# A graph-network kernel: cross-partition maximum on TensorE, first attention loads ahead, row lookups moved, wide output matmuls

### What does this kernel compute?

```python
# layer 0
messages = h_fwd[src] * direction[:, 0:1] + h_rev[src] * direction[:, 1:2]
scores = leaky_relu(einsum('ef,hf->eh', messages, attn), 0.2)
exp_scores = exp(scores - scores.max(axis=0, keepdims=True))   # the maximum over all edges
norm = exp_scores / (segment_sum(exp_scores, dst)[dst] + 1e-10)
x = layernorm(x + segment_sum(messages * norm, dst))           # 4 heads of 64 features
# layer 1
m = x @ W_n2m.T; q, k, v from m; e = edge_attr @ W_edge.T @ We.T
alpha = sum(q[dst] * (k[src] + e)) * scale                     # softmax per target
out = segment_sum((v[src] + e) * softmax(alpha), dst)
x_r = m @ Wskip.T + bskip
beta = sigmoid(concat([out, x_r, out - x_r]) @ Wbeta.T)
x = layernorm(x + (beta * x_r + (1 - beta) * out) @ W_m2n.T)
```

### Which lines change?

The maximum over partitions becomes a transpose on PE, a reduction and a scaling of a diagonal on DVE, and a matmul with ones on PE that spreads the result. POOL issues 8 lookups at the end of the node stage, 49 beside the segment chunks as before and 8 behind them; the attention stage does 131 in place of 147, 3 or 4 in each of its first seven steps and then 2 or 3, where it did 4 in eight steps and then 3. The clearing of `s_rows` and `a_edge` moves to POOL at the start of the segment stage. The first four loads of each kind of the attention stage are issued by SyncE at the end of the segment stage, the target rows behind the wait for the stores of `touched`; the row buffers are those of `node_x` and `node_x1`. The output matmul is 256 columns wide, once for each 128 rows, in place of twice 128.

```diff
-        AHEAD = CH
+        EARLY = 8
+        AHEAD = EARLY + CH + 8
+        chunk_rows_sb = S("chunk_rows", [P, 2, U, G, D])
...
-            xin = SS("node_x", [P, U, G, D])
-            x1 = SS("node_x1", [P, U, G, D])
+            xin, x1 = chunk_rows_sb[:, 0], chunk_rows_sb[:, 1]
...   (node stage, DVE)
+                dve.wait_ge(max_turned, 1)
+                link(v.tensor_reduce(head_max[:], banks[0:H, 0, 0:P], X, ALU.max))
+                v.tensor_scalar(head_diag[:], ident[0:H, 0:H], head_max[:], None, ALU.mult).then_inc(diag_ready, 1)
                 dve.wait_ge(gmax_ready, 1)
-                v.tensor_tensor(wexp[:], wexp[:], spread(gmax[:], 1, [P, T, H]), ALU.subtract).then_inc(shifted, 1)
+                v.tensor_tensor(wexp[:], wexp[:], spread(banks[:, 1, 0:H], 1, [P, T, H]), ALU.subtract).then_inc(shifted, 1)
...   (node stage, POOL)
                 pool.wait_ge(placed, 16 * G * CH)
-                pool.wait_ge(max_ready, 1)
-                g.partition_all_reduce(gmax[:], smax[:], P, bass.bass_isa.ReduceOp.max).then_inc(gmax_ready, 1)
+                for k in range(EARLY):
+                    find(k, last_node)
...   (node stage, PE)
+                pe.wait_ge(max_ready, 1)
+                t.transpose(banks[0:H, 0, 0:P], smax[:], ident[:]).then_inc(max_turned, 1)
+                pe.wait_ge(power_set, 3)
+                pe.wait_ge(diag_ready, 1)
+                t.matmul(banks[:, 1, 0:H], ones[:], head_diag[:], start=True, stop=True).then_inc(gmax_ready, 1)
...   (segment stage, POOL)
+                g.memset(rows[:], 0.0).then_inc(zeroed, 1)
+                g.memset(edge[:], 0.0).then_inc(edge_set, 1)
+                pool.wait_ge(edge_set, 1)
+                g.memset(edge[:, :, :, R:R + 1], 1.0).then_inc(edge_set, 1)
...
                 unrolled(CH, (fetch, 0), (find_first, 0))
+                for k in range(EARLY + CH, AHEAD):
+                    find(k, last_node)
...   (segment stage, SyncE; load_* hold the loads that the attention stage had)
                 pipeline(sp, CH, (load_mask, 0), (keep, 4))
+                for c in range(U):
+                    load_source(sp, c, c)
+                sp.wait_ge(edge_set, 2)
+                for c in range(U):
+                    load_edge(sp, c, c)
+                    load_mask_rows(sp, c, c)
                 for s in range(U):
                     sp.wait_ge(stored[s], 16 * len(range(s, CH, U)))
+                for c in range(U):
+                    load_target(sp, c, c)
...   (segment stage, DVE)
-                v.memset(rows[:], 0.0).then_inc(zeroed, 1)
...   (attention stage, SyncE: load_rows, load_edges and load_masks)
+                    if isinstance(c, int) and c < U:
+                        return
...   (attention stage, POOL)
-                g.memset(edge[:], 0.0).then_inc(prepared, 1)
...
                 def find_rest(c, slot, turn):
-                    reach = lambda c: min(AHEAD + 3 * c + min(c, 2 * U), T)
+                    reach = lambda c: min(AHEAD + 13 * c // 5 + min(c, 7), T)
...   (attention stage, PE)
                         y, cols = tile_pairs(6)[:, j, :], slice(j * P, (j + 1) * P)
+                        t.matmul(y, mix[:, cols], w_out[:, 0:D], start=True, stop=False)
                         for k in range(KD):
-                            half = slice(k * P, (k + 1) * P)
-                            t.matmul(y[:, half], mix[:, cols], w_out[:, half], start=True, stop=False)
-                            last = t.matmul(y[:, half], xdT[:, slot, k, cols], ident[:], start=False, stop=True, is_transpose=True)
+                            last = t.matmul(y[:, k * P:(k + 1) * P], xdT[:, slot, k, cols], ident[:], start=False, stop=k == KD - 1,
+                                            is_transpose=True)
```

More of the change, by code:

```diff
@@ L169, in gnn_kernel @@
         pad_low = S("pad_low", [P, 1])
-        gmax = S("gmax", [P, H])
         mrow = S("mask_rows_sb", [P, 3, NB, P], BF16)
@@ L176, in gnn_kernel @@
         place_of = S("places_found", [P, T], I32)
-        AHEAD = CH
+        EARLY = 8
+        AHEAD = EARLY + CH + 8
+        chunk_rows_sb = S("chunk_rows", [P, 2, U, G, D])
+        edge = S("a_edge", [P, U, G, R + 1])
+        mask_next = S("a_mask", [P, U, C], BF16)
+        pen = S("a_next_penalty", [P, U, C], BF16)
+        rows_in, edge_in, mask_in = ([nc.alloc_semaphore(f"a_{n}{i}") for i in range(U)] for n in ("rows_in", "edge_in", "mask_in"))
         tables_stored = nc.alloc_semaphore("tables_stored")
@@ L468, in turned, with load_source, load_target, load_edge @@
                 eng.wait_ge(sems_[slot], k * turn)
+        ea_full = ea64[0:(CH - 1) * C, :].rearrange("(c j p) f -> c p j f", p=P, j=G)
+        def load_source(sp, c, slot):
+            sp.dma_start(chunk_rows_sb[:, 0, slot].rearrange("p j d -> p (j d)"), chunk_of(xrows_c, CH - 1 - c)
+                         ).then_inc(rows_in[slot], 16)
+        def load_target(sp, c, slot):
+            sp.dma_start(chunk_rows_sb[:, 1, slot].rearrange("p j d -> p (j d)"), chunk_of(touched_c, CH - 1 - c)
+                         ).then_inc(rows_in[slot], 16)
+        def load_edge(sp, c, slot):
+            if isinstance(c, int) and c == 0:
+                for j in range(G):
+                    n = P if j < G - 1 else TAIL
+                    e0 = (T - G + j) * P
+                    sp.dma_start(edge[0:n, slot, j, 0:R], ea64[e0:e0 + n, :]).then_inc(edge_in[slot], 16)
+            else:
+                if isinstance(c, int):
+                    i = ea_full[CH - 1 - c]
+                else:
+                    i = ea_full[bass.ds(CH - 1 - c, 1)].rearrange("a p j f -> (a p) j f")
+                sp.dma_start(edge[:, slot, :, 0:R], i).then_inc(edge_in[slot], 16 * G)
+        def load_mask_rows(sp, c, slot):
+            m = maskd[1].rearrange("t p -> (t p)")[part(c, C)]
+            sp.dma_start(mask_next[:, slot, :], m.partition_broadcast(P)).then_inc(mask_in[slot], 16)
+            n = C - 1 if isinstance(c, int) and c == CH - 1 else C
+            flat = maskd[2].rearrange("t p -> (t p)")
+            m = flat[c * C + 1:c * C + 1 + n] if isinstance(c, int) else flat[bass.ds(c * C + 1, n)]
+            sp.dma_start(pen[:, slot, 0:n], m.partition_broadcast(P)).then_inc(mask_in[slot], 16)
         ectx = ctx.enter_context(ExitStack())
@@ L511, in gnn_kernel @@
             smax = SS("m_max", [P, H])
+            head_max = SS("m_head_max", [H, 1])
+            head_diag = SS("m_head_diagonal", [H, H])
+            ones = SS("m_ones", [H, P])
             (index_ready, place_ready, gathered, placed, rows_stored, s0_psum, s1_psum, s0_ready, s1_ready, both_a, both_b,
-             taken_a, taken_b, msgs_ready, chain, max_ready, gmax_ready, shifted, issued) = (sm("m_" + n) for n in ("index",
+             taken_a, taken_b, msgs_ready, chain, max_ready, max_turned, diag_ready, gmax_ready, shifted, issued) = (sm("m_" + n) for n in ("index",
              "place", "gathered", "placed", "rows_stored", "x0_psum", "x1_psum", "x0T", "x1T", "products_a", "products_b",
-             "taken_a", "taken_b", "msgs", "chain", "max", "gmax", "shifted", "issued"))
+             "taken_a", "taken_b", "msgs", "chain", "max", "max_turned", "diagonal", "gmax", "shifted", "issued"))
             x_in, out_stored = sems("node_x_in"), sems("node_stored")
@@ L583, in variance_1 @@
                     if isinstance(c, int) and c < 2:
-                        dve.wait_ge(power_set, 2)
+                        dve.wait_ge(power_set, 3)
                     sem_wait(dve, mv_ready, c)
@@ L678, in _ @@
                 g.memset(var[:], 1.0).then_inc(power_set, 1)
-                pool.wait_ge(power_set, 2)
+                g.memset(ones[:], 1.0).then_inc(power_set, 1)
+                pool.wait_ge(power_set, 3)
                 def rstds(c, slot, turn):
@@ L899, in gnn_kernel @@
             rec = SS("s_reciprocal", [P, 2, G * H])
-            rows_in, mask_in, stored = sems("s_rows_in"), sems("s_mask_in"), sems("s_stored")
+            fetched, s_mask_in, stored = sems("s_rows_in"), sems("s_mask_in"), sems("s_stored")
+            edge_set = sm("s_edge_set")
             (exps_ready, zeroed, weighted, turned_in, scanned, back_ready, den_ready, rec_ready, ratio_ready,
@@ L917, in fetch @@
                     for j in range(G):
-                        gather(rows[:, slot, j, :], x, last_i[:, c * G + j:c * G + j + 1], last_node, rows_in[slot])
+                        gather(rows[:, slot, j, :], x, last_i[:, c * G + j:c * G + j + 1], last_node, fetched[slot])
                 def find_first(c, slot, turn):
-                    find(c, last_node)
+                    find(EARLY + c, last_node)
                 unrolled(CH, (fetch, 0), (find_first, 0))
+                for k in range(EARLY + CH, AHEAD):
+                    find(k, last_node)
             @block.sync
@@ L929, in load_mask @@
                     m = maskd[0].rearrange("t p -> (t p)")[part(c, C)]
```

(42 more changed lines are left out.)

### What did one profiled run look like?

The page is one execution under the profiler, slowest core; times in us unless marked ns, Lnnn a source line. Parts: engine busy times, 40 slices in busy tenths (PEclk is TensorE's granted clock), DMA queues, the critical chain, the costliest instruction groups (busy, mean ns, idle before and its releaser), DMA issues. The chain is left out here.

```text
span 2429.5 us, 46205 instructions
## 1 busy us (share of the span) xinstructions
PE 2116.5 (87%) x9753; PEld 1428.3 (59%) x9753; DVE 2155.9 (89%) x6431; ACT 1797.2 (74%) x5199; POOL 1919.9 (79%) x1851
## 2 busy tenths in 40 slices
PE   2999999999999999994888782798999999999995
PEld 1677767777776777773555552455555555555553
DVE  3999999999999999994999994788898989989882
ACT  0899999999999999996555551477777777777774
POOL 1889989989899988995777774778888888878753
PEclk7999999999999999997655755899999999999997
DMA  2677767777777777763555554333333334343311
GB/s 64 198 249 245 245 238 240 245 251 250 237 239 242 249 245 247 237 233 126 162 168 168 167 166 141 114 105 104 125 110 112 119 105 129 104 128 106 111 37 36
DMA packets 185954, 412.84 MB, mean 170 GB/s; under 512 B 67077, under 2 KB 90648, under 8 KB 185884
## 3 DMA queue, kind: packets, MB, share of 16 engines
q1 hardware_dynamic: 135060, 335.15, 39.8%
q0 software_dynamic: 50176, 76.79, 11.4%
q10 hardware_dynamic: 648, 0.15, 0.0%
HBM read 258.09 MB, written 180.12 MB: 180 GB/s over the span
## 5 line engine op out<-in xcount | busy, mean ns | idle before, releaser
L843 ACT ACTIVATE node_squares<-node_x 128x256 bf16<-128x256 f32 x784 | 317.6, 408 | 81.9 <-DVE node_x L608 81.6
L768 PE MATMUL banks<-w_out,node_xrT 128*128 128x257 f32 x1568 | 371.8, 380 | 0.1
L768 PEld LDWEIGHTS banks<-w_out,node_xrT 128*128 128x128 f32 x1568 | 297.8, 190 | 125.0 <-issue 93.6
L608 DVE SCALAR_TENSOR_TENSOR node_x<-banks,node_beta,node_x 128x256 f32<-128x256 f32 x784 | 338.8, 478 | 9.7 <-ACT node_beta L828 6.9
L689 POOL TENSOR_TENSOR node_rstd<-node_var,node_power 128x8 f32<-128x8 f32 x196 | 330.3, 1685 | 15.4 <-DVE m_index L626 5.4
L994 ACT ACTIVATE s_weighted<-msgs,s_exp 128x64 f32 (+1 forms) x784 | 192.4, 333 | 138.7 <-DVE s_exp L948 138.7
L452 POOL DMA_INDIRECT places_found<-place,srcr_i x196 | 234.7, 1197 | 59.1 <-issue 56.4
L571 DVE BATCH_NORM_STATS2 node_stats<-node_x 128x6 f32<-128x256 f32 x784 | 273.5, 410 | 6.9 <-DMA node_x<-in_x 6.9
L456 POOL DMA_INDIRECT out<-a_out,first_i x196 | 211.5, 1079 | 64.7 <-issue 53.6
L752 PE MATMUL banks<-ident,node_x 128*128 128x128 f32 x1568 | 214.5, 280 | 55.2 <-DVE node_x L595 55.1
L452 POOL DMA_INDIRECT s_rows<-in_x,last_i x196 | 196.0, 1000 | 70.4 <-issue 59.4
(11 more groups left out here) (220 smaller groups left out, 5390.6 us busy)
## 6 DMA issues: line engine op xcount, KB each, us to landing
node_x<-in_x SPq DMA_DIRECT2D x196, 512.0 KB, 3.8
out<-node_out SPq DMA_DIRECT2D x195, 512.0 KB, 2.7
src_rows<-m_rows SPq DMA_DIRECT2D x49, 512.0 KB
touched<-s_total SPq DMA_DIRECT2D x49, 512.0 KB
a_rows<-src_rows SPq DMA_DIRECT2D x49, 512.0 KB, 3.5
a_rows<-touched SPq DMA_DIRECT2D x49, 512.0 KB, 4.6
s_mask<-mask_rows SPq DMA_DIRECT2D x49, 128.0 KB
a_mask<-mask_rows SPq DMA_DIRECT2D x49, 128.0 KB
```

The lines of the kernel that those rows point to most:

```text
L608: last = v.scalar_tensor_tensor(x2[:, slot, j, :], banks[:, 4 + j, 0:D], beta[:, slot, j:j + 1], x1[:, slot, j, :], ALU.mult, ALU.add)
L768: last = t.matmul(banks[:, 4 + j, 0:D + 1], xrT[:, slot % 2, j * P:(j + 1) * P], w_out[:], start=True, stop=True)
L843: a.activation(sq[:, slot, j, :], x2[:, slot, j, :], ACT.Square, accum_out=ssq[:, slot, j:j + 1]).then_inc(ssq_ready, 1)
```

### What were the times without the change?

| what | value |
|---|---|
| time, median of 3 (range) | 2429.78 us (2428.71 to 2431.47) |
| the profiled execution's own time; its span | 2431.22 us; 2429.5 us |
| busy PE, DVE, ACT, POOL | 2116.5, 2155.9, 1797.2, 1919.9 us |
| 1200 to 1400 us (segment): PE, DVE, ACT, POOL busy; clock | 162.3, 192.1, 117.3, 154.5 us; 0.61 |
| 2000 to 2100 us (attention): PE, DVE, ACT, POOL busy; clock | 94.0, 90.3, 73.3, 80.8 us; 1.00 |
| start of DVE's mix (L1502), early steps | 1606.38, 1625.17, 1643.12, 1661.10, 1679.02 us |
| the same, later, six steps apart | 1910.37 and 2015.96 us |
| DVE's mix of steps without output writes | 1589.03, 1606.38 us |
| POOL's last lookup in the segment stage ends | 1468.64 us |
| first operation of the attention block on POOL and ACT | 1483.12 us |
| DVE's wait for the first moved rows (a_stats, L1441) | 17.4 us |

### What happened to the run time?

Run time stayed within half a per cent, down by 0.14%.

| | time, median (range), us | of the kernel before in the same runs | ratio, 95% interval |
|---|---|---|---|
| before | 2431.04 (2428.71 to 2433.27) | | |
| changed | 2426.72 (2424.06 to 2432.11) | 2431.04 | 0.9986 [0.998, 0.9992] |

The change takes 4.3 us off the median, 0.18%; by the ratio in the table it is 0.14%. Forecast were 2419 us, 11 less than the 2429.78 us of before. The profiled execution of the changed kernel took 2432.11 us, the longest of its executions, with a span of 2429.4 us; a second profiled one (first experiment) took 2426.90 us with a span of 2425.2 us.

A forecast was written before the change was run, and what follows sets the result against it. The prediction took the stage seams and POOL's pace, saturated in early attention steps, as what matters. Savings of 1 (node seam), 0 (attention seam) and 11.6 us (loop) made about 12 us less, rounded down: 2419 us, within 2409 to 2429.

The forecast's parts named there:

- The maximum was priced at its visible place only: Node seam: exponential at 1132.85 us closes the block; without the partition reduction POOL is free at 1124.87, not 1130.95.
- The node block ends some 2.7 us later, and 3.47 us of clearing leave DVE's path, net 1 us less.: Node seam: eight POOL lookups, 10.4 us, end the block 2.7 us later; DVE loses 3.47 us clearing; net 1 us less.
- The attention seam: zero, give or take 4 us.: Attention seam: loads start about 3 us sooner, first moved rows issue perhaps 5 us later; net zero, give or take 4.
- 17 steps times 0.43 us, 22 times 0.15 us, and 1 us while the pipeline fills: 11.6 us.: Attention steps: POOL saturated early at 17.97 us; fewer lookups reach 17.45, saving 10.6 us, plus about 1 while filling.
- The wide output saves nothing.: Output matmul: two passes of 128 columns take 0.22 us, paced by columns; twice the width takes twice as long.
- The strongest way to the slower side: SyncE's issuing delays first moves by 5 us or more, DVE and PE loop keeps its pace: 2435 us; slower 0.08.

The follow-up runs named there:

- first experiment: The changed kernel run again with no edit, as reference beside the kernel before: 2425.97 us, ratio 0.9977 [0.9967, 0.9986].

### Why was the prediction wrong?

The forecast was 11 us less, mostly from a faster attention loop. Measured were 4.3 us less (2426.72 against 2431.04 us; 5.4 in a second comparison). The direction was right by luck; the size and nearly every term of the sum were not.

**The main cause.** The time is the difference of a large gain that was not foreseen and a large loss that was taken for nothing. With the maximum over partitions moved to PE and DVE alone, and nothing else, the kernel took 2418.15 us against 2431.37, 13.2 us less. The rest of the change, in which lay the two gains that the forecast added up, the clearing and the loop, gives 7.8 us of that back (2425.97 us for the whole change on the same chip). It does so at the stage seams: with the early loads put back the changed kernel took 2421.01 us, and with the moved lookups undone too, 2416.89 us.

**The maximum was priced at its visible place only.** The prediction saw that POOL would be free 6 us sooner but took the exponential's end, 1132.85 us, as what closed the node stage. It was POOL: the next stage began 5.65 us after POOL's last operation with the partition reduction and 5.66 us without it. That is 6.1 us gained. The other 7.5 us were some 370 us further on: POOL idled 7.51 us ahead of its first power in the attention stage, the last 7.1 us of them with its input ready, and without the reduction that wait was gone. The Trainium skill, "GPSIMD Engine Reference", section 2.1 Instruction dispatch, says that the first call of a freshly loaded kernel pays about 6 us for loading code with no instruction of its own in the profile; the trace agrees with that order, 5.70 us idle ahead of the reduction and 7.51 us ahead of the next power after it. That code is loaded in those two waits is the page's explanation; the runs show that both go when the reduction goes.

**"The node block ends some 2.7 us later, and 3.47 us of clearing leave DVE's path, net 1 us less."** It was 0.7 us more (20.85 to 21.58 us from DVE's last reduction to the first segment operation). The clearing was foreseen rightly: the first segment operation stands 0.04 us behind the stage's start in place of 4.32, and the stage is no longer for it (338.32 against 338.57 us). But the stage begins 5.0 us later and not 2.7 (21.54 against 16.53 us after that reduction), since the sum counted from the exponential, which ends 1.90 us behind POOL, and the stage follows eight lookups after 6.30 us in place of 5.65.

The eight lookups cost more than this net shows. Without them, and with the clearing on POOL, the 21.58 us are 10.49: 10.4 us of issuing on the engine that sets the end, and 0.65 us longer until the next stage. Part of it they hid. Without them the clearing began together with DVE's first two copies, which took 3.58 us in place of 0.25, and the segment stage was 3.6 us longer (342.09 against 338.50 us). So the lookups cost about 7.5 us net here, and in a kernel without them the clearing on POOL brings 0.5 us: a start 4.3 us sooner and a stage 3.8 us longer than with the maximum moved alone. The Trainium skill, "SBUF — State Buffer", section "SBUF: two separate sides", says that GpSimd and a VectorE operation in a two-port mode share a pair of ports under an exclusive lock, held for a whole instruction. The trace agrees, with copies that end when the 3.51 us clearing does; that the lock is the cause was not tried by itself. The change itself escaped this by luck: there POOL begins to clear 0.35 us after DVE's first copy, just behind the end of the second, and not 0.03 us after it.

**"The attention seam: zero, give or take 4 us."** The first power came 0.7 us later than before, counted from the last segment total (32.59 against 31.90 us; 2.8 us later in another execution). But 7.5 us of idle time had gone from this stretch, so loads and lookups cost about 8 us here. The prediction had the first moved rows issued 5 us later, since about 9 us of issuing on SyncE would hold back the block's end, and landing slightly earlier. The issuing took 13.4 us and the stage began 1 us behind it, 14.74 us after the last total. Yet the first move waited another 3.8 us, and started 9.5 us later than before (18.55 against 9.06 us); the first statistics came 4.0 us later (25.2 against 21.2 us).

What the move waited for was not the block's end but the target rows of its chunk. In seven of eight profiles, with early loads and without, it starts 0.84 to 0.85 us after they land. It writes only over source rows, but both loads count on one semaphore (`rows_in`), and POOL waits for both. The change issues the target rows last, 11.85 us after the last total, behind the source rows, edges and masks; before they were SyncE's second load, issued at 4.10 us. The stores of `touched`, which they have to wait for, had landed 8.8 us ahead of their issue. So the early loads were early for everything but what the first move needs. Target rows ahead of edges and masks were not tried. From there on POOL issues in order: its first power stands behind the moves of two chunks and starts 3.7 us after its input is ready (1513.12 against 1509.39 us).

The prediction also took the eight lookups behind the segment stage as free, since DVE was still busy beside them. They end 3.5 us after the last total, and with the loads put back the next stage begins 6.02 us behind them; they delay the first power by about 4.3 us then (29.33 against 25.00 us).

**"17 steps times 0.43 us, 22 times 0.15 us, and 1 us while the pipeline fills: 11.6 us."** Measured: 4.8 us up to step 10 (240.63 to 235.84 us from the first power, with the maximum on PE and the loads put back in both), 0.9 us of it in the first step, and nothing after. The size failed because averages were read as a state. POOL set the pace in steps 3 to 10 alone, at 17.93 to 17.98 us after a first one of 18.79; from step 12 the steps already ran in a cycle of four, 17.44, 17.44, 17.58 and 18.12 us, mean 17.65. A long step of 18.07 us stays in every four with fewer lookups, so their number does not make it; the forecast had it in its average of 17.60 us. (The 0.43 us do not follow from the forecast's own figures either: from 17.97 to 17.45 are 0.52.) The uneven number of lookups even costs: steps of 17.39 us with three lookups in each became 17.60 and 17.52 here and there, 1.9 us over steps 11 to 48 (651.01 to 652.92 us), of which 1.5 us came back behind the last step.

**"The wide output saves nothing."** Nearly so. The block on PE went from 2.76 to 2.71 us, with the same columns in half as many matmuls, and most late steps became 0.05 us shorter, 17.44 to 17.39; with the old lookups that is 2.3 us over steps 11 to 48 (653.36 to 651.01 us), which the uneven lookups then mostly took back. That the wide output is what shortened them is a reading of the equal 0.05 us: it was not tried alone, and that kernel differed in the clearing and the shared buffers too.

**The strongest way to the slower side** was early loads that delay the first moves by 5 us or more, with a loop that doesn't speed up, 2435 us. The moves were delayed by 9.5 us, the loop did gain 4.8, and this sum too missed the same 13 us of gain.

### What carries over to other kernels?

A stage that ends with a barrier ends with its slowest engine and whatever that engine still has under way, so look at every engine's last operation and its distance to the next stage's first, and put filler work only on one that is not last. When loads are moved ahead of a barrier, issue first what the first operation behind it waits for, by its semaphore and not only by its data. Price an operation that is rare on its engine together with the first ordinary operation behind it, even hundreds of microseconds later. List the step times one by one before calling an engine the bound of a loop: one average over two regimes promised more than twice what was there.

### What did the runs show of the hardware?

- Replacing one partition reduction of 0.39 us busy time took 13.2 us off: 5.70 us idle ahead of it and 7.51 us ahead of the next power, both marked as waiting for nothing that the profile shows.
- From POOL's last operation of the node stage to the next stage's first: 5.65 to 5.67 us without lookups at its end, 6.30 us behind eight lookups, 6.02 us in the same place of the segment stage, and 10.63 us when they had been issued beside some 5.5 MB of loads (eight of 512 KB and twelve of 128 KB). The last of eight lookups had landed 4.9 us ahead of the next stage at the node seam and 4.5 us at the other. That the later starts wait for the lookups to land fits these numbers but was not tried by itself.
- Where SyncE's issues came last, the next stage began 0.96 to 0.97 us behind them, in three profiles.
- DVE's two copies of 128x16 took 3.58 us beside a clearing of 3.51 us on POOL, 0.25 us without it.
- From DVE's last mix to the kernel's end it took 25.3 to 25.5 us with the old pace of lookups and 22.1 to 23.8 us with the new one, whatever else was changed. 1.6 us of it lie behind the last write on POOL (9.4 against 7.8 us). Why is open.
